# Side work of a cross-attention moved between the units of its softmax pipeline

### Which function is being tuned?

```python
def attention(queries, keys, values, mask, Wq, Wk, Wv, Wo):   # 16 heads of 32, 154 keys
    q = einsum("bsd,hdk->bhsk", queries, Wq)
    k = einsum("bsd,hdk->bhsk", keys, Wk)
    v = einsum("bsd,hdk->bhsk", values, Wv)
    p = softmax(where(mask == 0, -inf, q @ k.T / sqrt(32)))
    o = einsum("bhst,bhtk->bhsk", p, v)          # heads side by side
    return einsum("bsd,ed->bse", o, Wo)

def mole(x, W, b, A, B, R):                       # 3 experts of rank 8
    gates = softmax(x @ R)
    return x @ W + b + (1 / 8) * sum over experts of (gates * (x @ A)) @ B

x = x + attention(layernorm(x), ctx, ctx, mask, Wq, Wk, Wv, Wo)     # x: 4 x 2048 x 512
x = x + mole(relu(mole(layernorm(x), W1, b1, A1, B1, R1)), W2, b2, A2, B2, R2)   # hidden 2048
```

### What was edited?

Only the tables change, and a long line is joined. Both V products stand in unit 6, Q(0,3) moves from unit 8 to 7, PV(0,0) is cut in two over units 8 and 9, PV(0,1) is made whole in unit 11, Q(1,0) is cut in two over units 12 and 14, X(0,0) and X(0,1) move from 27 to 28, and PV(1,1) is made whole in 29. The lists of the other engines move with them; in unit 0 VectorE now has the row statistics 1 and 2 and a low half of wq, and GpSimd's y sums stand two units earlier.

```diff
@@ -71,13 +71,13 @@
     2: [("Q", 0, 1, WHOLE)],
     3: [("K", 3)],
     4: [("Q", 0, 2, WHOLE)],
-    6: [("V", 0)],
-    7: [("V", 1)],
-    8: [("Q", 0, 3, WHOLE)],
-    9: [("PV", 0, 0, WHOLE)],
-    11: [("PV", 0, 1, 0)],
-    12: [("PV", 0, 1, 1)],
-    13: [("Q", 1, 0, WHOLE)],
+    6: [("V", 0), ("V", 1)],
+    7: [("Q", 0, 3, WHOLE)],
+    8: [("PV", 0, 0, 0)],
+    9: [("PV", 0, 0, 1)],
+    11: [("PV", 0, 1, WHOLE)],
+    12: [("Q", 1, 0, 0)],
+    14: [("Q", 1, 0, 1)],
     15: [("PV", 0, 2, 0)],
     16: [("PV", 0, 2, 1)],
     17: [("Q", 1, 1, 0)],
@@ -90,86 +90,80 @@
     24: [("Q", 1, 3, WHOLE)],
     25: [("Y", 0, 3, WHOLE)],
     26: [("PV", 1, 0, WHOLE)],
-    27: [("X", 0, 0), ("X", 0, 1)],
-    28: [("PV", 1, 1, 0)],
-    29: [("PV", 1, 1, 1)],
+    28: [("X", 0, 0), ("X", 0, 1)],
+    29: [("PV", 1, 1, WHOLE)],
     30: [("X", 0, 2), ("X", 0, 3)],
     31: [("PV", 1, 2, 0)],
 }
 SPARE = [("M", 1), ("V", 1)]
-TAIL = [("PV", 1, 2, 1), ("Z", 0), ("PV", 1, 3, WHOLE), ("Y", 1, 0, WHOLE), ("Y", 1, 1, WHOLE), ("Y", 1, 2, WHOLE),
-        ("Y", 1, 3, WHOLE)]
+TAIL = [("PV", 1, 2, 1), ("Z", 0), ("PV", 1, 3, WHOLE), ("Y", 1, 0, WHOLE), ("Y", 1, 1, WHOLE), ("Y", 1, 2, WHOLE), ("Y", 1, 3, WHOLE)]
 
 
 PREPARE_HI = {
     0: [("wk", 3), ("wq", 1)],
     1: [("wq", 2)],
-    2: [("lora", 0), ("wv", 0)],
-    3: [("wv", 1), ("wv", 2)],
-    4: [("wv", 3), ("wq", 3)],
-    6: [("lora", 1)],
+    3: [("lora", 0), ("wv", 0), ("wv", 1), ("wv", 2)],
+    4: [("wv", 3)],
+    5: [("wq", 3), ("lora", 1)],
     7: [("lora", 2)],
     8: [("lora", 3)],
     9: [("xT", 1, 0)],
-    10: [("xT", 1, 1), ("xT", 1, 2)],
-    11: [("xT", 1, 3)],
-    13: [("wo", 0)],
-    14: [("wo", 1)],
-    15: [("wo", 2)],
-    16: [("wo", 3)],
+    10: [("xT", 1, 1), ("xT", 1, 2), ("xT", 1, 3)],
+    11: [("wo", 0)],
+    12: [("wo", 1)],
+    16: [("wo", 2)],
+    17: [("wo", 3)],
     29: [("wf", 0)],
     31: [("wf", 1)],
 }
 
 PREPARE_LO = {
-    0: [("stats", 0, 1), ("centre", 1)],
-    1: [("wq", 1), ("stats", 0, 2), ("centre", 2)],
-    2: [("stats", 0, 3), ("centre", 3)],
-    3: [("wq", 2)],
-    4: [("lora", 0)],
-    5: [("wq", 3)],
+    0: [("centre", 1), ("stats", 0, 1), ("wq", 1), ("stats", 0, 2)],
+    1: [("centre", 2)],
+    2: [("stats", 0, 3)],
+    3: [("centre", 3), ("wq", 2)],
+    5: [("lora", 0)],
+    6: [("wq", 3)],
     9: [("mask", 1)],
-    10: [("xT", 1, 0)],
-    12: [("xT", 1, 3)],
-    14: [("stats", 1, 0)],
+    10: [("xT", 1, 0), ("xT", 1, 1)],
+    12: [("stats", 1, 0)],
     15: [("stats", 1, 1)],
     16: [("stats", 1, 2)],
     17: [("stats", 1, 3)],
-    23: [("ln", 0, "stats")],
-    24: [("ln", 1, "stats")],
-    25: [("ln", 2, "stats"), ("ln", 0, "norm")],
-    26: [("ln", 1, "norm")],
-    27: [("ln", 2, "norm"), ("ln", 3, "stats")],
+    22: [("ln", 0, "stats")],
+    23: [("ln", 1, "stats")],
+    24: [("ln", 2, "stats"), ("ln", 0, "norm")],
+    25: [("ln", 1, "norm")],
+    26: [("ln", 3, "stats")],
+    28: [("ln", 2, "norm")],
     29: [("ln", 3, "norm")],
 }
 
 POWERS = {
-    0: [("stats", 0, 1), ("wk", 3)],
-    1: [("stats", 0, 2)],
-    2: [("stats", 0, 3)],
-    14: [("stats", 1, 0)],
-    15: [("stats", 1, 1)],
+    0: [("stats", 0, 1), ("stats", 0, 2), ("wk", 3)],
+    1: [("stats", 0, 3)],
+    13: [("stats", 1, 0)],
+    14: [("stats", 1, 1)],
     16: [("stats", 1, 2)],
     17: [("stats", 1, 3)],
 }
 POOL = {
-    2: [("wv", 0)],
-    3: [("wv", 1), ("wv", 2)],
-    4: [("wv", 3)],
-    6: [("lora", 1)],
-    7: [("lora", 2)],
+    2: [("wv", 0), ("wv", 1)],
+    3: [("wv", 2), ("wv", 3)],
+    4: [("lora", 1)],
+    6: [("lora", 2)],
     8: [("lora", 3)],
-    10: [("xT", 1, 1), ("xT", 1, 2)],
-    14: [("wo", 0)],
-    15: [("wo", 1)],
-    16: [("wo", 2)],
+    10: [("xT", 1, 2)],
+    11: [("xT", 1, 3), ("wo", 0)],
+    13: [("wo", 1)],
+    15: [("wo", 2)],
     17: [("wo", 3)],
-    21: [("y", 0)],
-    22: [("y", 1)],
-    23: [("y", 2), ("ln", 0)],
-    24: [("ln", 1)],
-    25: [("y", 3), ("ln", 2)],
-    27: [("ln", 3)],
+    19: [("y", 0)],
+    20: [("y", 1), ("ln", 0)],
+    22: [("ln", 1), ("y", 2)],
+    23: [("y", 3)],
+    24: [("ln", 2)],
+    26: [("ln", 3)],
     29: [("wf", 0)],
     31: [("wf", 1)],
 }
```

### What does the profiler show before the change?

One profiled execution on the slowest core, in us unless ns is written; L12 is line 12 of the kernel. 1 busy time (PEld: TensorE's weight loads), 2 busy tenths in 40 slices (PEclk: granted clock), 3 DMA queues, 4 the chain that ended last, 5 costly groups with the idle time before them and its releaser, 6 DMA issues.

```text
span 375.9 us, 4885 instructions; the slowest of 8 cores (368.9 to 375.9 us)
## 1 busy us (share of the span) xinstructions
PE 355.9 (95%) x1674; PEld 288.1 (77%) x1674; DVE 186.3 (50%) x567; ACT 158.4 (42%) x457; POOL 98.0 (26%) x119
## 2 busy tenths in 40 slices
PE   7776998989999999999999999999999999999995
PEld 7555877758888777887887787778677787878774
DVE  4779699889888995434253434223441010101024
ACT  2767788988887896302131313123211010101020
POOL 9165667749566575000000000000000000000000
PEclk9999799899999999999899999999999999999999
DMA  6995105300003023008930000000020000000002
GB/s 147 310 294 125 45 2 215 122 2 0 1 3 113 0 51 120 0 0 252 347 127 2 0 1 2 0 0 2 0 113 0 0 2 0 0 0 2 0 0 112
DMA packets 12471, 23.59 MB, mean 63 GB/s; under 512 B 960, under 2 KB 3520, under 8 KB 11968
## 3 DMA queue, kind: packets, MB, share of 16 engines
q1 hardware_dynamic: 12448, 23.30, 20.3%
HBM read 20.25 MB, written 2.10 MB: 59 GB/s over the span
## 4 chain that ended last, share of the span: by engine, by line
PE 75%; DVE 10%; DMA 5%; SPq 3%; ACT 3%; issue 2%; POOL 1%; DVEq 0%; ACTq 0%
PE bank L672 23%; PE bank L635 23%; PE bank L572 15%; PE bank L654 4%; DMA wk_raw<-Wk 3%; DVE probs L1146 3%; PE bank L486 2%; PE bank L643 2%; PE bank L496 2%; SPq L444 1%; DVE pT L994 1%; ACT probs L887 1%; DMA keys<-k_parts 1%; PE bank L602 1%; DVE qT L994 1%
## 5 line engine op out<-in xcount | busy, mean ns | idle before, releaser
L1176 DVE SCALAR_TENSOR_TENSOR hid_pair<-bank,hid_pair 128x512 fp32r<-128x512 f32 x30 | 20.6, 691 | 125.9 <-ACT hid_pair L928 125.9
L928 ACT ACTIVATE hid_pair<-bank 128x512 fp32r<-128x512 f32 x30 | 17.8, 598 | 148.4 <-PE bank L643 148.4
L635 PE MATMUL bank<-xnT,wf_late 128*128 128x512 f32 x312 | 77.7, 397 | 0.0
L635 PEld LDWEIGHTS bank<-xnT,wf_late 128*128 128x128 f32 x312 | 59.2, 190 | 15.4
L672 PE MATMUL bank<-wf_late,hid_pair 128*128 128x512 f32 x288 | 70.9, 393 | 0.0
L672 PEld LDWEIGHTS bank<-wf_late,hid_pair 128*128 128x128 f32 x288 | 54.2, 189 | 12.1
L887 ACT ACTIVATE probs<-probs,neg_top 128x154 f32<-128x154 f32 x128 | 52.5, 416 | 5.9 <-DVE neg_top L1146 5.7
L1146 DVE CUSTOM_DVE_ANT_0 probs<-bank,bias,rstd 128x154 f32<-128x154 f32 x128 | 40.7, 374 | 11.5 <-PE bank L486 9.8
L1344 POOL TENSOR_TENSOR normed<-probs,inv_total 128x512 f32<-128x512 f32 x32 | 33.4, 1043 | 37.2 <-DVE inv_total L1155 35.3
L486 PE MATMUL bank<-keys,qT 128*128 128x308 f32 x128 | 27.7, 328 | 4.8 <-DMA keys<-k_parts 2.7
L1294 POOL TENSOR_TENSOR rstd<-var_eps,minus_half 128x1 f32<-128x1 f32 x16 | 10.3, 644 | 77.8 <-DVE var_eps L1065 66.2
(11 more groups left out here) (123 smaller groups left out, 492.1 us busy)
## 6 DMA issues: line engine op xcount, KB each, us to landing
wf_late_raw<-Wf SPq DMA_DIRECT2D x2, 2048.0 KB, 20.5
out<-xrow SPq DMA_DIRECT2D x8, 256.0 KB, 2.1
wf_late_raw<-Wf SPq DMA_DIRECT2D x1, 1536.0 KB, 12.3
xT_raw<-xT SPq DMA_DIRECT2D x4, 256.0 KB, 8.5
xrow<-x SPq DMA_DIRECT2D x4, 256.0 KB, 13.0
wv_raw<-Wv SPq DMA_DIRECT2D x1, 1024.0 KB, 18.1
xT_raw<-xT SPq DMA_DIRECT2D x1, 1024.0 KB, 5.9
wo_raw<-Wo SPq DMA_DIRECT2D x1, 1024.0 KB, 9.5
```

What stands on the lines that cost most here:

```text
L635: pe.matmul(f1_bank[j % 2][:, :], wf(j, 0, i)[:, c * P:(c + 1) * P], xnT[:, k, c, :], start=(n == 0), stop=False)
L928: nc.scalar.activation(hid(j, HI), f1_bank[j % 2][:, :], ACT.Relu).then_inc(h_hi, 1)
L1176: nc.vector.scalar_tensor_tensor(out=hid(j, LO), in0=f1_bank[j % 2][:, :], scalar=0.0, in1=raw(hid(j, HI)), op0=ALU.max, op1=ALU.subtract) ...
```

### How fast was the old version?

| | before |
|---|---|
| time, median of 3 (lowest to highest) | 378.7 us (377.9 to 380.1) |
| the profiled execution: time / span of its slowest core | 377.66 us / 375.9 us |
| spans of the 8 cores | 368.9 to 375.9 us |
| TensorE matmuls, busy | 355.9 us (95%) |
| VectorE / ScalarE / GpSimd, busy | 186.3 us (50%) / 158.4 us (42%) / 98.0 us (26%) |
| chain that ended last, by engine | TensorE 75%, VectorE 10%, DMA 5%, ScalarE 3% |

### What happened to the run time?

The kernel now needs 1.1% less time.

The changed kernel takes 373.2 us (median of 4 runs, 372.47 to 375.33) against 378.3 us for the kernel before (4 runs, 376.94 to 380.1): ratio 0.9894, 95% interval 0.9863 to 0.9925, so 1.1% faster. The ratio is estimated over fast runs and is not the quotient of the two medians (0.9865).

The account below looks back on a forecast made before the run. TensorE, busy 95% of the span, was taken as the bound, with only the attention's 32 units able to move. 378.7 us less 1.7 for repaid waits plus 0.5 at the start gave 377.5 us, range 373.8 to 381.0.

Parts of the forecast that it names:

- repaid waits: Attention behind the start: about half of TensorE's 3.5 us of pT_left and score waits goes, 1.7 us.
- the 3.5 us of pT_left and score waits: TensorE behind the start: 2.0 us in three places for pT_left, 1.5 us in two for unread score rows.
- some 4.8 us as lost to it: Clock below full: 37 to 46 us at mean 0.66, 64 to 84 us at 0.91; some 3 and 1.8 us lost.
- The step on GpSimd: GpSimd, units 19 to 21: y(0) waits for its product, unit 20's normalising runs behind y; cost put at 0.
- the lag of three units: Attention: by the three-unit lag, unit 20's normalising, delayed behind y, still arrives just in time.
- The cost at the start: Units 1 to 4: K(1) comes 1.5 to 2 us later, delaying key DMAs; only 0.5 us reaches unit 4.
- the way to slower: Start: key DMAs 1.8 us later, 0.7 us more clock lost, no waits repaid: 381.2 us; slower had chance 0.24.
- The returning wait: Units 10 and 13, empty of side products: some waiting returns there, given no separate size.

Follow-up runs that it names:

- one kernel: Only V, Q(0,3), PV(0,0) and PV(0,1) moved in TensorE's list, against the kernel before; ratio 0.9968 (0.9945 to 0.9991), 375.05 us.
- the late units alone: Only units 19 to 29 moved (y, layernorm steps, X(0,0), X(0,1), PV(1,1)), against the kernel before; ratio 0.9966, 375.03 us.
- the start's moves alone: Only units 0 to 6's entries for halves of wq, wv, lora and first-tile row statistics moved, against the kernel before; ratio 1.0015, 376.17 us.

### Why the prediction had the direction right and the size too small

The forecast was 378.7 us less 1.7 us of repaid waits plus 0.5 us at the start, 377.5 us; measured were 373.2 us, 1.1% less than before at a ratio of 0.9894 (0.9863 to 0.9925). With a chance of 0.40 for faster by over 0.5%, the forecast had left the direction open.

**The main cause of the gain** lies in units 6 to 17, the middle of the attention: with these units' moves alone the kernel ran at 0.9916 of the time of before (0.989 to 0.9942), about 3.2 us of some 4. Two parts of it show. With only the V products, one Q product and the first PV blocks moved, the kernel ran at 0.9968, and the mean span of the cores fell by 1.3 us; units 4 to 11 went from 27.3 to 26.4 us, and which wait this repays was not traced. With the lists of side work (row statistics and halves of xT and wo of units 10 to 17) moved as well, the mean span lay 2.3 us below that of before, and units 11 to 21, on cores at full clock, took 34.9 us instead of 35.8. Before, a row statistic stood for 1.09 us on VectorE ahead of its reading of unit 15's scores, and TensorE's next score matmuls took 1.12 us in pieces; with the lists moved they took 0.72 us. That this statistic is the entry that counts is read from the trace; it was not moved alone.

The most visible wait was not the main cause. Before, VectorE's list put 1.41 us of subtraction for qT (the queries of the second tile) ahead of pT_left (the turned probabilities of the keys past 128), and TensorE stood 1.26 us for pT_left at unit 15. With the lists moved this wait stayed, and the gain came all the same; with the product that makes qT, Q(1,0), cut in two over units 12 and 14 instead, so that qT came behind pT_left, the wait turned into one of 1.21 us for qT, and the mean span lay 1.2 us below that of before, no more than without the cut. With both it lay 3.0 us below, a little more than with the lists, at the edge of the noise. In the trace pT_left began at 80.69 us, right behind qT's end. The Trainium skill (PSUM — Partial Sum Buffer, Engine vs sequencer instructions) says of VectorE that its queue is strictly first in, first out; the trace agrees.

**The repaid waits were the term that was mis-sized.** The forecast took half of the 3.5 us of pT_left and score waits for repaid, 1.7 us, and gave the clock nothing, though it named some 4.8 us as lost to it. The idle went about as forecast: from unit 3 on, these waits fell on the median core from 4.0 to 2.2 us. But the time from unit 4 to the end of the attention fell by 5.1 us on the median core, from 105.5 to 100.4, and only 1.2 us of it in the last units, told below. So the step that failed is pricing a late VectorE by TensorE's idle alone. Beside the idle it cost score matmuls that ran in pieces (1.12 us instead of 0.72), which no idle row shows, and it cost clock. In units 11 to 17 five of eight cores of before ran partly at 1.2 GHz (a mean granted clock of 0.86 to 0.92), one of eight with only the moves in units 6 to 17 and none with the whole change. On one kernel, with the same 97 matmuls, a core at full clock took 21.65 us for this stretch and one at a mean of 0.93 took 23.12; 0.7 us of this came back in units 17 to 21. The fall came behind TensorE's waits at unit 11 on four cores of before and behind that of unit 15 on one. The Trainium skill (TensorE: Matmul & The Clock Gate, Part 1) says that a gate passes half or all of the clock's pulses by how busy the array has lately been. The two levels agree with the rows of this stretch. Over the timed runs with only the moves in units 6 to 17, the mean span fell by 3.0 us and the clock lost in it by 0.9, from 4.3 to 3.4 us, so the larger part of the gain is not clock. This count holds the idle start and end of a span too, and which cores lose clock differs from run to run, so the clock's share is an estimate.

**A gain was left out.** The forecast gave the moves of X and PV(1,1) in units 27 to 29 no term. With the late units alone the kernel ran at 0.9966 (0.9947 to 0.9986), 1.3 us: from unit 27 to the end of the attention 17.9 us became 16.7, 0.8 us of it waits for scores, pT_left and the like.

**The step on GpSimd was right.** Unit 20's normalising now stands behind y(0), for which GpSimd idled 3.64 us, and it was forecast to cost nothing by the lag of three units. Units 21 to 27 took 23.8 us before and after.

**The cost at the start came out about right, its route only in part.** The forecast had the key product K(1) come 1.5 to 2 us later and 0.5 us of that reach unit 4. Counted from the first score matmul, K(1)'s low half began 2.0 us later on the median core (5.2 us before, 7.2 after), though the wq half ahead of it took 0.69 us on the slowest core and not the 1.55 us read from before. Units 0 to 4 took 14.4 us before and 15.2 after, and with the start's moves alone the ratio was 1.0015 (0.9993 to 1.0037). Part of the route was another: the longest wait for the keys fell from 4.1 to 1.9 us, and a wait of 1.4 to 2.4 us for unread scores came ahead of unit 2 on six of eight cores. The clock that the way to slower feared for was lost there, a mean of 1.2 us a core in units 0 to 4 instead of 0.1, but units 4 to 17 lost 1.1 us instead of 2.9.

**The returning wait** was forecast for unit 13, left without a side product, and came there: 1.11 us ahead of unit 14's scores. It lies within the net figures above.

### What carries over to other kernels?

When an engine with a fixed list is late, look at everything that stands ahead of the late result on it, and not only at the item in front of the longest wait. Moving that item may only hand the wait to the next one: 1.26 us for pT_left became 1.21 us for qT, and nothing was gained. Judge a move by the time from a point ahead of it to one well behind it: removing the longest wait alone took units 11 to 21 from 35.8 to 36.3 us on cores at full clock, and moving the lists, with that wait in place, to 34.9. And price a wait of TensorE by its stretch, not by its idle alone: matmuls behind late results run in pieces, and a core that fell to the lower clock lost another 0.8 us by unit 21.

### What did the runs show beyond expectation?

What one stretch gains the next may pay back: with the start's moves alone units 4 to 11 took 2.0 us less (25.3 against 27.3), units 0 to 4 took 0.8 us more and 11 to 17 0.5, and pT_left waits grew to as much as 2.3 us. The mean span of the cores still fell by 0.8 us, but the slowest core, which is the metric, showed no gain. The clock also fell where TensorE did not wait: in the profiled execution of before, the feed-forward part of cores on one die took up to 215.8 us instead of 213.4 with TensorE busy for 215.1 of it, at a granted clock of 0.81 for 12 to 19 us; in the profiled executions of the seven other kernels every core took 213.4 to 213.8 us. What set that off is open.
